# Output, query/key and value products from split operands in a fused attention and feed-forward block

### Which function is being tuned?

```python
# 8 batches, L = 256, D = 512, all float32
def block(x, cond):
    h = causal_depthwise_conv(x, cond)                 # 8 taps
    a = alibi_attention(h)                             # 16 heads of 32, causal
    x = x + a @ out_w.T + out_b                        # "projection"; x is x1 in the kernel
    Q, K, V = Wq @ x, Wk @ x, Wv @ x                   # contraction over the 256 rows
    y = masked_attention(Q, K, V)                      # 16 heads of 16 over 512 columns
    return x + ffn(y)                                  # spline-made weights, silu(gate) * up, down
```

### What does the change do?

From the second batch on, the three stages become three fp32r matmuls each (high by high, high by low, low by high). The weights are split once in the first batch: their low parts replace the plain weights, their high parts go to DRAM and are loaded in every batch into parts of q2 and k2 that are idle then; fixed rows of the stacks that this overwrites are loaded again. The attention outputs and x1 get their high part from ScalarE and their low part from VectorE. The query and key products alternate over the halves of x1, and the mask rows are written in two parts. out_w and w2 are first copied within DRAM.

```diff
+            def three_terms(out, stat_h, stat_l, moving_h, moving_l, start, stop):
+                nc.tensor.matmul(out, r(stat_h), r(moving_h), start=start, stop=False, skip_group_check=True)
+                nc.tensor.matmul(out, r(stat_h), r(moving_l), start=False, stop=False, skip_group_check=True)
+                return nc.tensor.matmul(out, r(stat_l), r(moving_h), start=False, stop=stop, skip_group_check=True)
...
-                    last = nc.tensor.matmul(psum[:, t, :], o1[:, c, t * P:(t + 1) * P], out_w[:, c, :],
-                                            start=c == 0, stop=c == CT - 1, skip_group_check=True)
+                    else:
+                        last = three_terms(psum[:, t, :], o1_h[:, c, rows], o1_l[:, c, rows],
+                                           out_h[:, c, :], out_w[:, c, :], c == 0, c == CT - 1)
...
+                if not first:
+                    pe.wait_ge(S["w2_high"], fed(b, "w2_high", 16))
+                for t, i in product(range(LT), range(2)) if not first else ((0, 0), (1, 0), (0, 1), (1, 1)):
...
+                            last = three_terms(psum[:, banks[o], :], w2_h[:, i, t, rows], w2[:, i, t, rows],
+                                               x1_h[:, t, :], x1_l[:, t, :], t == 0, t == LT - 1)
...
 # VectorE, outputs and x1
+                    nc.vector.tensor_tensor(inv1[:], psum[:, 6 + g % 2, 0:L], inv1[:], ALU.mult)\
+                        .then_inc(S["o1_made"], 1)
+                    dve.wait_ge(S["o1_high"], fed(b, "o1_high", g + 1))
+                    nc.vector.tensor_tensor(r(o1_l[:, g, :]), inv1[:], o1_h[:, g, :], ALU.subtract)\
                         .then_inc(S["o1_out"], 1)
...
                     nc.vector.tensor_tensor(x1[:, t, :], psum[:, t, :], x1[:, t, :], ALU.add)\
+                        .then_inc(S["x1_made"], 1)
+                for t in range(0 if first else LT):
+                    dve.wait_ge(S["x1_high"], fed(b, "x1_high", t + 1))
+                    nc.vector.tensor_tensor(r(x1_l[:, t, :]), x1[:, t, :], x1_h[:, t, :], ALU.subtract)\
                         .then_inc(S["x1_out"], 1)
...
 # ScalarE
+                def o1_high(g):
+                    act.wait_ge(S["o1_made"], fed(b, "o1_made", g + 1))
+                    nc.scalar.activation(r(o1_h[:, g, :]), inv1[:], ACT.Copy).then_inc(S["o1_high"], 1)
...
+                    if p % 2 and p >= 5 and not first:
+                        o1_high(p // 2 - 2)
...
-                    wait("pv1_ready", CT)
+                    for g in range(CT - 2, CT):
+                        o1_high(g)
                     silu(b, 0)
                     inter_rounded(b, 0)
+                    for t in range(LT):
+                        act.wait_ge(S["x1_made"], fed(b, "x1_made", t + 1))
+                        nc.scalar.activation(r(x1_h[:, t, :]), x1[:, t, :], ACT.Copy).then_inc(S["x1_high"], 1)
...
 # SyncE, one batch
+                    for e in range(2):
+                        row = e * ROWS2
+                        sp.dma_start(q2[row + ONE2:row + MAX2, 0:2, :, :].rearrange("p g i n -> p (g i n)"),
+                                     key_dram[2:6, 0:2 * 2 * D]).then_inc(S["refixed"], 16)
...
+                mask_rows2(0)
                 for g in range(NG):
+                    if g == 2:
+                        wait("v2_ready", CT)
+                        if not first:
+                            for e in range(2):
+                                row = e * ROWS2
+                                sp.dma_start(q2[row + ONE2:row + MAX2, 2:4, :, :].rearrange("p g i n -> p (g i n)"),
+                                             key_dram[2:6, 0:2 * 2 * D]).then_inc(S["refixed2"], 16)
+                                sp.dma_start(k2[row + MAX2:row + END2, 2:4, :, :].rearrange("p g i n -> p (g i n)"),
+                                             key_dram[2:4, 0:2 * 2 * D]).then_inc(S["refixed2"], 16)
+                        mask_rows2(2)
                     stacks2(g)
...
                 if not last:
+                    wait("t2_ready", 2 * 2 * CT)
+                    sp.dma_start(out_high_flat, high_out).then_inc(S["out_high"], 16)
                     stacks1(b + 1)
                     wait("conv_step", 2 * TAPS)
                     sp.dma_start(h_in[:, :, TAPS - 1:], x_lanes[b + 1]).then_inc(S["x_loaded"], 16)
+                    wait("t2_ready", NP)
+                    sp.dma_start(w2_high_flat, high_w2).then_inc(S["w2_high"], 16)
```

More of the change, by code:

```diff
@@ L2 @@
 from contextlib import ExitStack
+from itertools import product
 import concourse.bass as bass
@@ L136 @@
     "q2_ready": LT, "k2_ready": LT, "q2_out": LT, "k2_out": LT, "high2": 2, "low2": 2,
-    "v2_ready": CT, "v2_out": CT, "aug_step": 3, "aug_high": 1, "aug_low": 1, "aug_rows": 64,
+    "v2_ready": CT, "v2_out": CT, "aug_step": 3, "aug_high": 1, "aug_low": 1, "aug_rows": 64, "aug_rows2": 64,
     "s2_ready": NS, "s2_max": NS, "max2_turned": NG, "max2_high": NG, "max2_low": NG,
@@ L147 @@
     "down_step": NT - 1, "sum_ready": LT, "sum_out": LT, "xr_loaded": 16, "out_stored": 16,
+    "out_high": 16, "w2_high": 16, "refixed": 32, "refixed2": 64, "o1_made": CT, "o1_high": CT, "x1_made": LT, "x1_high": LT,
 }
@@ L166, in block_program @@
     key_dram = nc.dram_tensor("key_rows", (6, H1 * L), F32, kind="Internal").ap()
+    plain_out = nc.dram_tensor("plain_out", (D, D), F32, kind="Internal").ap()
+    plain_w2 = nc.dram_tensor("plain_w2", (3 * L, L), F32, kind="Internal").ap()
+    high_out = nc.dram_tensor("high_out", (P, CT * D), F32, kind="Internal").ap()
+    high_w2 = nc.dram_tensor("high_w2", (P, 3 * LT * L), F32, kind="Internal").ap()
     alibi_dram = nc.dram_tensor("alibi_rows", (4, H1 * L), F32, kind="Internal").ap()
@@ L230, in block_program @@
         warm = sb("warm", [P, 1])
+        out_flat, w2_flat = out_w[:].rearrange("p c n -> p (c n)"), w2[:].rearrange("p i t n -> p (i t n)")
+        made_high = [probs[:, 0].rearrange("p e n -> p (e n)"),
+                     probs[:, 1].rearrange("p e n -> p (e n)")[:, 0:3 * LT * L]]
+        out_high_flat = q2[:].rearrange("p g i n -> p (g i n)")[:, 0:CT * D]
+        w2_high_flat = k2[:].rearrange("p g i n -> p (g i n)")[:, 2 * 2 * D:2 * 2 * D + 3 * LT * L]
+        out_h = out_high_flat.rearrange("p (c n) -> p c n", c=CT)
+        w2_h = w2_high_flat.rearrange("p (i t n) -> p i t n", i=3, t=LT)
+        x1_h, x1_l = q2[:, 2], q2[:, 3]
+        o1_h, o1_l = [high[:, i * 1024:(i + 1) * 1024].rearrange("p (c n) -> p c n", c=CT) for i in range(2)]
         halves = probs[:, 1].rearrange("p e n -> p (e n)")
@@ L262, in block_program @@
         bias_loaded = sem("bias_loaded")
+        plain_copied = sem("plain_copied")
         big_loaded = sem("big_loaded")
+        weights_high = sem("weights_high")
+        weights_low = sem("weights_low")
+        high_stored = sem("high_stored")
         qk_loaded = [sem(f"qk_loaded{c}") for c in range(CT)]
@@ L369, in _ @@
             sp.dma_start(alibi_dram.rearrange("i (h n) -> h i n", n=L), alibi).then_inc(alibi_stored, 16)
-            sp.dma_start(out_w[:], out_wT.rearrange("(c p) n -> p c n", p=P)).then_inc(big_loaded, 16)
-            sp.dma_start(w2[:].rearrange("p i c n -> p (i c) n"), w2T.rearrange("(m p) n -> p m n", p=P))\
-                .then_inc(big_loaded, 16)
+            sp.dma_start(plain_out, out_wT).then_inc(plain_copied, 16)
+            sp.dma_start(plain_w2, w2T).then_inc(plain_copied, 16)
             sp.dma_start(d_rows[:], wd_rows).then_inc(rows_loaded, 16)
@@ L378, in _ @@
             stacks1(0)
+            sp.wait_ge(plain_copied, 32)
+            sp.dma_start(out_w[:], plain_out.rearrange("(c p) n -> p c n", p=P)).then_inc(big_loaded, 16)
+            sp.dma_start(w2[:].rearrange("p i c n -> p (i c) n"), plain_w2.rearrange("(m p) n -> p m n", p=P))\
+                .then_inc(big_loaded, 16)
             def store_sorted(n):
@@ L426, in stacks2, with mask_rows2 @@
                                              part[src:src + DH, off:off + 1024]).then_inc(S[f"stack2_{g}"], 16)
-                wait("aug_low", 1)
[L429 to L433, removed]
-                for g in range(NG):
+                def mask_rows2(g):
+                    for e in range(2):
+                        for i, part in enumerate((aug_h, aug_f)):
+                            row = e * ROWS2 + ONE2 + 2 * i
+                            sp.dma_start(k2[row:row + 2, g:g + 2, :, :].rearrange("p g i n -> p (g i) n"),
+                                         part[:, None, :].broadcast_to([2, 4, D])).then_inc(S["aug_rows2" if g else "aug_rows"], 16)
+                wait("aug_low", 1)
+                mask_rows2(0)
+                for g in range(NG):
+                    if g == 2:
+                        wait("v2_ready", CT)
+                        if not first:
+                            for e in range(2):
+                                row = e * ROWS2
[4 more added lines that the diff above has]
```

(89 more changed lines are left out.)

### What does the profiler show before the change?

How to read it: one execution, slowest core, us unless ns; L and a number is a source line. 1 busy time by engine, 2 the same in 40 slices (tenths; PEclk the granted TensorE clock), 3 DMA queues, 4 the chain that set the end, 5 groups by cost and what they waited for, 6 DMA issues and landing times.

```text
span 1296.5 us, 20804 instructions
## 1 busy us (share of the span) xinstructions
PE 1192.3 (92%) x7400; PEld 682.4 (53%) x7400; DVE 743.9 (57%) x1173; ACT 501.4 (39%) x699; POOL 344.8 (27%) x201
## 2 busy tenths in 40 slices
PE   5685799999999999999999999999999999999988
PEld 4342245564555645565545645556455655556335
DVE  7666644558445773558535683557734684457812
ACT  1131244325532265224633256323643245322652
POOL 3283780092003800075000910047000830000000
PEclk9887679999999999999999999999999999999999
DMA  8989604382226704275134913267043732257024
GB/s 307 297 317 281 201 2 114 137 214 92 54 64 178 241 24 114 100 180 164 24 94 150 240 52 75 64 193 210 19 114 132 193 118 50 67 167 228 18 116 177
DMA packets 81057, 180.89 MB, mean 140 GB/s; under 512 B 14468, under 2 KB 54356, under 8 KB 71284
## 3 DMA queue, kind: packets, MB, share of 16 engines
q1 hardware_dynamic: 65104, 119.62, 33.2%
q10 hardware_dynamic: 14592, 55.86, 12.7%
q0 software_dynamic: 1280, 4.20, 0.9%
HBM read 106.41 MB, written 21.14 MB: 98 GB/s over the span
## 4 chain that ended last, share of the span: by engine, by line
PE 72%; DVE 8%; DMA 7%; POOL 5%; SPq 3%; issue 3%; ACT 2%; ACTq 0%; DVEq 0%; POOLq 0%
PE psum L1196 9%; PE psum L1147 8%; PE psum L967 8%; PE psum L1007 5%; PE psum L973 4%; PE psum L996 4%; PE psum L1009 4%; PE psum L1008 4%; PE psum L985 4%; PE psum L1101 4%; DVE max L868 4%; PE psum L1112 3%; PE psum L1183 3%; PE psum L1064 3%; SPq L425 3%
## 5 line engine op out<-in xcount | busy, mean ns | idle before, releaser
L868 DVE TENSOR_REDUCE max<-psum 128x1 f32<-128x512 f32 x512 | 326.2, 684 | 121.8 <-PE psum L1147 120.3
L705 ACT ACTIVATE probs<-psum 128x1024 f32<-128x1024 f32 x256 | 248.0, 1022 | 158.5 <-PE psum L1183 157.3
L1147 PE MATMUL psum<-k,q 52*128 52x512 f32 x512 | 198.1, 511 | 32.2 <-DMA k<-low 17.0
L555 POOL TENSOR_TENSOR h<-h_in,tap 128x1024 f32<-128x1024 f32 x7 | 13.3, 1897 | 611.9 <-DVE low L772 611.9
L1147 PEld LDWEIGHTS psum<-k,q 52*128 52x128 f32 x512 | 85.2, 194 | 160.3 <-DVE max L868 102.4
L1196 PE MATMUL psum<-probs,v 128*32 128x512 f32 x1024 | 140.7, 622 | 0.4 <-ACT probs L705 0.3
L1183 PE MATMUL psum<-q,k 54*128 54x512 f32 x512 | 113.8, 444 | 14.3 <-ACT probs L705 7.4
L565 POOL TENSOR_TENSOR h<-h,products 128x1024 f32<-128x1024 f32 x49 | 116.5, 2378 | 3.8
L1007 PE MATMUL psum<-stack 128*128 128x512 f32 x256 | 108.2, 423 | 0.0
L770 DVE CAST high<-low 128x1024 fp32r<-128x1024 f32 x32 | 24.9, 779 | 143.2 <-ACT low L586 115.4
L967 PE MATMUL psum<-h,qkv_w 128*128 128x256 f32 x448 | 103.5, 384 | 0.6 <-POOL h L565 0.6
(11 more groups left out here) (112 smaller groups left out, 1595.7 us busy)
## 6 DMA issues: line engine op xcount, KB each, us to landing
stack<-wd_sorted ACTq DMA_DIRECT2D x40, 1024.0 KB, 6.4
stack<-wd_sorted SPq DMA_DIRECT2D x24, 1024.0 KB, 6.9
stack<-high SPq DMA_DIRECT2D x128, 128.0 KB, 2.4
stack<-low SPq DMA_DIRECT2D x64, 128.0 KB, 2.4
q<-high SPq DMA_DIRECT2D x128, 64.0 KB, 4.0
k<-high SPq DMA_DIRECT2D x128, 64.0 KB, 4.1
h_in<-in_x_lanes SPq DMA_DIRECT2D x9, 512.0 KB, 4.0
x<-in_x_rows SPq DMA_DIRECT2D x8, 512.0 KB, 5.3
```

What stands on the lines that cost most here:

```text
L705: nc.scalar.activation(probs[:, u // 2 % 2, u % 2 * 2:u % 2 * 2 + 2, :], psum[:, 2 + u % 2 * 2:4 + u % 2 * 2, :], ACT.Exp)\
L868: nc.vector.reduce_max(max2[:, g, e, i, t:t + 1], psum[:, bank, :], AX_X).then_inc(S["s2_max"], 1)
L1147: nc.tensor.matmul(psum[:, banks[s], :], r(q2[rows, g, i, t * P:(t + 1) * P]), r(k2[rows, g, i, :]), start=True, stop=True).then_inc(S["s2 ...
```

### How fast was the old version?

| | |
|---|---|
| time, median of 3 | 1302.64 us (1294.46 to 1304.24) |
| the profiled execution | 1298.3 us, span 1296.5 us |
| TensorE matmul busy | 1192.3 us (92%) |
| VectorE busy | 743.9 us (57%) |
| ScalarE busy | 501.4 us (39%) |
| chain that ended last | PE 72%, DVE 8%, DMA 7%, POOL 5%, SPq 3% |
| L1101 (projection), whole run | 128 matmul instructions, 57.1 us |
| L1112 (queries, keys) | 128 matmul instructions, 56.2 us |
| L1120 (values) | 128 matmul instructions, 28.9 us |

### What happened to the run time?

Change in run time: +0.92%.

The changed kernel takes 1315.45 us (median of 8 runs, 1304.17 to 1322.7) against 1302.76 us for the kernel before (8 runs, 1294.46 to 1305.58): the ratio is 1.0092, with a 95% interval of 1.0051 to 1.0133. That is 12.7 us more, though TensorE's busy time fell from 1192.3 to 1173.3 us. The profiled execution after is the longest of its eight (1322.7 us, span 1320.9), 7 us over their median, and the one before (1298.3 us, span 1296.5) lies 4 us under the median before, so totals are read from the medians, and stretches of a batch from the traces.

What follows compares the result with a forecast made beforehand. TensorE was taken to carry the chain, its 2.9 us saved per batch eaten by waits; 14 us lost in the loop plus 2 us in the first batch gave 1302.6 + 16 = 1318 us, 8 times in 10 between 1284 and 1338.

Steps and rivals of the forecast that it cites:

- 16 products at 0.69 us instead of 0.87 give TensorE 2.9 us a batch back: Output projection, query and key products: three rounded matmuls of 0.23 us replace each product, 20 us less over seven batches.
- The value products, counted as little: Value products on TensorE: their matmuls are half as wide, so they were said to gain little.
- x1's passes stop TensorE for about 1.5 us, the outputs' for about 1.7: ScalarE copy and VectorE pass behind the second residual addition and each output group make TensorE wait, eating the gain.
- The query split and its copies start later and the scores wait for them: Queries close after six of eight groups instead of four; split and copies start about 1.5 us later, holding the scores.
- Eight more transfers push SyncE's queue by about 5 us, and the rows of maxima come late: SyncE, ahead of the row maxima: up to 0.65 us an issue; the last row, 6 us later, misses the shifted scores.
- the margin of 3.5 us: Before the change, the last row of maxima lands by 598.6 us, 3.5 us ahead of the shifted scores at 602.12.
- The loop loses 2.0 us a batch, 14 us, and the first batch 2 us: Whole kernel: seven loop batches lose 14 us, and rounding and storing the weights in the first batch costs 2 us more.

Runs made afterwards that it cites:

- The loop alone: The changed kernel without rounding, storing and subtracting the weights in the first batch, the copies within DRAM kept: 1312.92 us, 9.7 us over the kernel before.

### Why was the prediction nearly right, and which terms were off?

The main cause: three rounded matmuls are cheaper for TensorE than one float32 product, but their operands need a ScalarE and a VectorE pass between the stages, and TensorE, which had gone from stage to stage without a wait, now stands for them: in the batch compared it idles 3.8 us from the gate and up products to the first scores, against 0.3 us before. With these passes left out and all else of the loop kept, the kernel took 1291.55 us, 21.4 us less than the same loop with them (1312.92) and 11.7 us less than the kernel before (1303.23). The set-up in the first batch (copies of the weights within DRAM, their rounding and their stores) adds 5.4 us (1308.65 us with it alone).

- *16 products at 0.69 us instead of 0.87 give TensorE 2.9 us a batch back.* Right in kind, somewhat over-sized. In the batch compared, the busy time of the 8 query and key products went from 6.86 us to 5.67, 0.71 each, and that of the 8 of the projection from 6.97 to 6.07, 0.76 each: 2.1 us together. The value products, counted as little, gave 0.64 us (3.55 to 2.91). TensorE's busy time in the stretch fell by 2.7 us. The Trainium skill ("FP8 and Floating Point Precision", section "TensorE Precision Notes") says that true float32 takes four passes through the array; the trace agrees with 0.87 us for a float32 product against 0.23 for a rounded matmul, a ratio of 3.8.
- *x1's passes stop TensorE for about 1.5 us, the outputs' for about 1.7.* Right: 1.4 us, and 0.4 + 0.9 = 1.3 us.
- *The query split and its copies start later and the scores wait for them.* Right in kind: the wait for the last key copy went from 0.3 to 0.4 us in the batches of the loop to 0.9 to 1.5 us.
- *Eight more transfers push SyncE's queue by about 5 us, and the rows of maxima come late.* This step failed. Ten issues ahead of the maxima are new, but six of them are loads from DRAM at 0.26 to 0.39 us, and with the mask rows in two parts the first four query copies issue in 2.46 us instead of 4.00. From the first query copies to the last row of maxima SyncE took 40.7 us before (555.54 to 596.24) and 42.45 after (726.30 to 768.75), 1.75 us more. Counted from the first scores, the last of these rows was issued 29.7 us later in the kernel before and 33.0 us later in the changed one. That is 3.3 us more and not 6, so that the margin of 3.5 us that the rows had before just held: the shifted scores start 35.6 us behind the first scores in both batches (566.57 to 602.12; 735.79 to 771.42). TensorE waited for these rows in one of the seven batches of the trace, 1.1 us. Without the loads that the split adds, and with the mask rows still in two parts, the kernel took 1308.99 us against 1312.92; these 3.9 us are loose, as the intervals of the two overlap.
- *The loop loses 2.0 us a batch, 14 us, and the first batch 2 us.* The sum of 16 us was near the 12.7 measured, and that is in part luck: its parts were off in opposite directions. The loop alone lost 9.7 us, with the copies within DRAM counted in, as the rows of maxima were hardly ever late. In the batch compared the new waits are 3.9 us against 2.7 us of saved work. The first batch was under-sized: 5.4 us (2.6 to 7.6 by the interval) instead of 2. The prediction gave no working for the 2 us and did not count the copies within DRAM. The DMA engines of that batch are busy 92% up to 150 us, and 3.5 MB more went through them; that this is what it costs is argued and not shown, and the copies within DRAM, the stores and ScalarE's order were not separated.

### What carries over to other kernels?

Price a cheaper matmul together with the passes that make its operands: where two stages of TensorE follow each other through one tile, a pass between them can become a wait, and in the batch compared three such waits and a later copy cost 3.9 us against 2.7 us of saved work. A set-up that is done once is not free either: here it cost 5.4 us, in a first batch whose DMA engines were 92% busy. Before blaming a longer DMA queue, compare when its last reader starts in both traces. And before taking one batch for the loop, read the same stretch in all of them: here whole batches lost between 0.2 and 4.2 us.

### What did the runs show of the hardware that was not expected?

A wait of TensorE can cost more than its length. Behind a wait of 1.9 us for a DMA the granted clock was 0.54 to 0.64 over the next 3.6 us in five of six batches, that is, mostly 1.2 GHz. Eight throwaway matmuls, 1.97 us together, in that wait kept it at 1.00, and the kernel went from 1330.15 to 1319.45 us although the scores started no sooner; 8.7 of these 10.7 us lie in the stretch behind the wait. The Trainium skill ("TensorE: Matmul & The Clock Gate", section "A second HAM failure mode: psum-queue depth-cycling") tells of a kernel in which frequent short idle pieces between groups of matmuls made the clock swing between half and full rate; these two runs agree as far as a single wait in each batch goes. Behind the waits that the change itself brings, 0.9 to 1.5 us, the clock stayed at 1.00 in that stretch of all seven batches. A wait as short as these is not always free of it: the kernel before waits 1.1 us at the turn of the first maxima, and in three of its six loop batches the clock was 0.90 over the 17.6 us from there, which take 16.0 to 16.6 us at 1.00.

Writing the same mask rows in two transfers of four copies each instead of one of eight made the kernel 21.2 us faster (1330.15 to 1308.99 us) in the form without the loads that the split adds. The wait for the last key copy was 1.9 us against 0.8, 7.7 us over seven batches, and filling that wait took off 10.7 us: together 18.4 of the 21.2. The kernel before writes these rows in one transfer too, and its first four query copies take 4.00 us to issue; there TensorE still has work and waits only 0.3 us for the last key copy.
